# Attention 1 alone: the last values ahead of the last key piece, the output projection next, the values' projection last

## The chip, the cores and the metric

The kernel runs on one core of one Trainium2 chip. The metric is device time in microseconds of one execution; lower is better. The kernel before was timed in three runs.

## The reference

Eight sequences of 128 tokens with 128 features go through four blocks. `D` is 128 and `H` is 16.

```python
c  = mixture(x)                       # shared and picked experts, weighted by a gate
q, k, v = c @ Wq, c @ Wk, c @ Wv      # attention 1: 16 heads of 64
x  = x + softmax(q k^T / 8) v @ Wo + bo
u  = layernorm(x + adapter(x)) * gamma[lang] + beta[lang]
y  = layernorm(u) * ln1_w
u  = u + attention2(y)                # causal, 16 heads of 8
x  = x + u + moe(layernorm(u) * ln2_w)     # 8 experts, the best 2 of each token
```

All of it is float32; only the scores of attention 2 are made from bfloat16 pieces.

## The kernel before

The engines' programs are written out by hand and meet at semaphores. Each engine runs its own list in order, so an instruction that waits holds everything behind it on its engine.

After an opening part for the mixture, 14 steps (0 to 13) run as a pipeline over the sequences, each step in four places `g` (one group of four heads each) and an ending. In step `s` sequence `s+1` is projected to q, k and v (`pn`), sequence `s` gets its scores and softmax (`n1`), sequence `s-1` its weighted values and output projection (`c1`), sequence `s-2` goes through the adapter and both norms (`a`); attention 2 of sequences `s-4` and `s-5` follows (`n2`, `c2`) and the router (`r`). The condition `step < HG` with `HG = 4` picks the steps before attention 2 begins. `c1` exists from step 1, `a` from step 2: so the change reaches steps 1, 2 and 3, and the adapter parts of it steps 2 and 3.

What the parts are on TensorE (PE): `transpose_probs` (L659) turns four normalised probability tiles, `score1` (L641) makes four heads' scores, `project(b, j)` makes a sixth of the projections (j 0 and 1 are q, 2 and 3 the two key pieces, all L623; 4 and 5 the two value pieces, L626), `values1(b, g)` (L674) is probability times values, `output1` (L683) the output projection, `y_transpose` (L705) and `project2` (L710 to L712) the start of attention 2.

The banks of PSUM that order them are these. All six pieces of `project` write one bank, `b_proj`: piece 3 waits until VectorE (DVE) has copied piece 2 (`evac_k`, L1165), piece 4 until it has copied piece 3, and piece 5 until ScalarE (ACT) has copied piece 4 (`evac_v`, L979). The values and the output projection share one bank, `b_out1`: `values1(2)` overwrites what `values1(0)` wrote, so it waits for DVE's copy of the first half:

```python
if g == 2:
    pe.wait_ge(oT_done, 2 * b + 1)     # evac_o(b, 0), L1172
```

`output1` waits for the copy of the second half, `evac_o(b, 1)`. DVE also has the row maxima (`rowmax`, L1149), the reciprocals of the row sums (`inverse`, L1158) that release GpSimd's `normalise` (L442), the norms of the adapter (`standardise`, L1180, then L1270, L1271 and `variance`, L1175 to L1177; `y_s` at L1297), and at the end of a step the copy of y transposed (L1316), `combine` (L1109, L1111) and the addition that gives x2 (L1322).

GpSimd (POOL) normalises the probabilities, makes the reciprocal roots of the variances (`power`, L447), and splits q and k of attention 2 into pieces that SyncE's DMAs carry to DRAM and back.

Of the kernel before, what the change touches and what calls it, by code (L numbers as in the profile page):

```python
# [25 lines left out]
HG = 4  # L26
# [5 lines left out]
def build_program(nc, x, itype, ilang, exp_wi, exp_wo, sh_wi, sh_wo, gate_vecs, gate_w1, gate_w2,  # L32
# [16 lines left out]
    with ExitStack() as ctx:  # L49
# [446 lines left out]
        def _(pe):  # L496
# [190 lines left out]
            def adapter_transpose(a):  # L687
                pe.wait_ge(x2_done, a + 1)
                if a:
                    pe.wait_ge(qk_done, a)  # L690
                    pe.wait_ge(v_done, a)
                nc.tensor.transpose(b_adapt[:, 0:P], x2[:, a, :], ident[:, :]).then_inc(f1_mm, 1)
# [39 lines left out]
            def values2(b, g):  # L732
                m = b * NG + g
                if g == 0 and b:
                    pe.wait_ge(u2_done, b)
                pe.wait_ge(v_done, b + 1)
                pe.wait_ge(pT_done[1], m + 1)
                for j in range(HG):
                    cols = slice(32 * j, 32 * (j + 1))
                    last = mm(b_out2[cols, 0:P], v2[b % 4][:, g * P + 32 * j:g * P + 32 * (j + 1)],  # L740
                              probT[1][m % 4][:, j, :], start=(g == 0), stop=(g == NG - 1))
                last.then_inc(pv_done[1], 1)
# [79 lines left out]
            for step in range(n_steps):  # L822
                pn, n1, c1, a, n2, c2, r = at_step(step)
                if step == 2:
                    gate_in(1)
                for g in range(NG):
                    slot = NG * step + g
                    if c1 is not None:
                        transpose_probs(0, c1, g)
                    if n1 is not None:  # L830
                        score1(n1, g)
                    if a is not None and g == 0:
                        adapter_transpose(a)
                    if pn is not None:
                        project(pn, g)
                    if c1 is not None and g == 2:
                        values1(c1, 0)
                        values1(c1, 1)
                    if slot in up_in_slot:
                        up(up_in_slot[slot])  # L840
                    if slot in down_in_slot:
                        down(down_in_slot[slot])
                    if step == 2 and g == 0:
                        gate_out(1)
                    if c2 is not None:
                        transpose_probs(1, c2, g)
                    if n2 is not None:
                        score2(n2, g)
                    if a is not None and g == 0:
                        adapter_in(a)  # L850
                    if a is not None and g == 1:
                        adapter_out(a)
                    if c2 is not None and g == 2:
                        values2(c2, 0)
                        values2(c2, 1)
                    moe(step, g)
                if c1 is not None:
                    values1(c1, 2)
                    values1(c1, 3)
                if c2 is not None:  # L860
                    values2(c2, 2)
                    values2(c2, 3)
                if pn is not None:
                    project(pn, 4)
                if a is not None:
                    y_transpose(a)
                if c2 == B - 1:
                    output2(c2)
                moe(step, "w")
                if c1 is not None:  # L870
                    output1(c1)
                moe(step, "a")
                if r is not None:
                    z_transpose(r)
                if a is not None:
                    project2(a)
                if pn is not None:
                    project(pn, 5)
                moe(step, "b")
                if r is not None and r % GM == GM - 1:  # L880
                    router(r // GM)
                moe(step, "c")
                if c2 is not None and c2 < B - 1:
                    output2(c2)
                moe(step, "d")
# [148 lines left out]
        def _(dve):  # L1034
# [126 lines left out]
            def evac_k(b, half):  # L1161
                dve.wait_ge(proj_done, 6 * b + 3 + half)
                if b >= 2:
                    dve.wait_ge(scores[0], NG * (b - 1))
                v.tensor_copy(k1[b % 2][:, 4 * half:4 * half + 4, :],  # L1165
                              b_proj[:, :].rearrange("p (c k) -> p c k", c=4)).then_inc(k_evac, 1)

            def evac_o(b, half):
                dve.wait_ge(pv_done[0], NG * b + 2 * half + 2)
                if b:  # L1170
                    dve.wait_ge(wo_done, b)
                v.tensor_copy(oT1[:, 4 * half:4 * half + 4, :], b_out1[:, :]).then_inc(oT_done, 1)  # L1172

            def variance(k, src, done):
                link(v.bn_stats(stat[:, k, :], src))  # L1175
                link(v.bn_aggr(mv[:, k, :], stat[:, k, :]))
                v.tensor_scalar(veps[:, k:k + 1], mv[:, k, 1:2], EPS, None, ALU.add).then_inc(done, 1)  # L1177
# [74 lines left out]
            for step in range(n_steps):  # L1252
# [3 lines left out]
                for g in range(NG):  # L1256
                    slot = NG * step + g
                    if n1 is not None:
                        rowmax(0, n1, g)
                        if g:  # L1260
                            inverse(0, n1, g - 1)
                    if a is not None and g == 0:
                        dve.wait_ge(f1_mm, 5 * a + 1)
                        v.tensor_copy(x2T[:, :], b_adapt[:, 0:P]).then_inc(x2T_done, 1)
                    if pn is not None and g >= 2:
                        evac_k(pn, g - 2)
                    if a is not None and g == 2:
                        dve.wait_ge(rstd_done, 2 * a + 1)
                        standardise(0, xn[:, :], x3[:, :])
                        link(v.tensor_tensor(xg[:, :], xn[:, :], agam[a % 2][:, :], ALU.mult))  # L1270
                        v.tensor_tensor(u_all[:, a, :], xg[:, :], abet[a % 2][:, :], ALU.add).then_inc(u_done, 1)  # L1271
                        dve.wait_ge(u_done, a + 1)
                        variance(1, u_all[:, a, :], var_done)
                    if slot in up_in_slot:
                        relus(up_in_slot[slot])
                    if slot in down_in_slot:
                        job_out(down_in_slot[slot])
                    if step == 2 and g == 0:
                        gate_max(1)
                    if n2 is not None:  # L1280
                        rowmax(1, n2, g)
                        if g:
                            inverse(1, n2, g - 1)
                    if c1 is not None and g == 2:
                        evac_o(c1, 0)
                    if a is not None and g == 1:
                        dve.wait_ge(f1_mm, 5 * a + 3)
                        dve.wait_ge(x2b_done, a + 1)
                        link(v.tensor_tensor(x3[:, :], b_adapt[:, 256:384], x2b[:, :], ALU.add))
                        variance(0, x3[:, :], var_done)  # L1290
                    if step == 2 and g == 1:
                        gate_norm(1)
                    if a is not None and g == 3:
                        dve.wait_ge(rstd_done, 2 * a + 2)
                        standardise(1, yn[:, :], u_all[:, a, :])
                        dve.wait_ge(ld_ffn, 80)
                        v.tensor_tensor(y_s[:, :], yn[:, :], ln1_bc[:, :], ALU.mult).then_inc(y_done, 1)  # L1297
                    if r is not None and g == 1:
                        dve.wait_ge(rstdz_done, r + 1)
                        standardise(2, zn[:, :], u2[:, :])  # L1300
                        v.tensor_tensor(z_s[:, :], zn[:, :], ln2_bc[:, :], ALU.mult).then_inc(z_done, 1)
                    if g == 0 and step in weights_at:
                        router_weights(weights_at[step])
                    moe_adds(step, g)
                if n1 is not None:
                    inverse(0, n1, NG - 1)
                if c1 is not None:
                    evac_o(c1, 1)
                if n2 is not None:
                    inverse(1, n2, NG - 1)  # L1310
# [67 lines left out]
```

## Time and profile before

| | |
|---|---|
| median of three runs | 347.5 us (347.38 to 347.61) |
| profiled execution | 348.27 us |
| its span, first to last instruction | 346.4 us |
| PE busy | 318.7 us, 92% of the span |
| DVE busy | 194.7 us, 56% |
| ACT busy | 192.6 us, 56% |
| POOL busy | 125.1 us, 36% |
| mean granted clock of TensorE | 0.994 |

The profile is of one execution; its span leaves out what lies before the first and behind the last instruction, 1.87 us. A matmul's end is modelled, so where one matmul follows another without a gap, the second's start lies somewhat before the first one's end, and the length of a stage is best read from start to start.

### The profile page before, as it was taken

What the parts mean: (1) busy time and instruction counts of PE and PEld (TensorE: products, weight loads), DVE (VectorE), ACT (ScalarE), POOL (GpSimd) and SP (SyncE); (2) the same over time, 40 slices, a digit from 0 to 9 for tenths busy, and PEclk for the clock granted to TensorE, in tenths of its full rate; (3) what the DMA queues carried; (4) which work ended last, traced back from release to release, by engine and by line L of the source; (5) the groups of instructions that cost most, each with busy time, mean ns of one, the idle gap of its engine ahead of it and who ended that gap; (6) DMA issues with size and microseconds to landing.
All of it is one profiled execution on the core that took longest, in us unless ns stands there. A gap on an engine that the chain in (4) does not pass through costs nothing.

```text
span 346.4 us, 7573 instructions
## 1 busy us (share of the span) xinstructions
PE 318.7 (92%) x2524; PEld 248.3 (72%) x2524; DVE 194.7 (56%) x622; ACT 192.6 (56%) x689; POOL 125.1 (36%) x177
## 2 busy tenths in 40 slices
PE   7999999989999999998999999879898798889896
PEld 7456965764788877776777776658796686769786
DVE  1722225523334494858668586686855776654662
ACT  1221223154673747478596785995858568864132
POOL 3020200001222245456546555567444474243130
PEclk9999999999999999999999999999999899999999
DMA  4996670420006612314141230411304023000000
GB/s 130 288 339 212 165 241 1 137 86 0 2 0 227 123 29 62 82 47 84 32 98 27 60 65 20 107 36 48 70 2 109 7 65 67 0 18 0 3 15 17
DMA packets 51298, 27.05 MB, mean 78 GB/s; under 512 B 26428, under 2 KB 47804, under 8 KB 51132
## 3 DMA queue, kind: packets, MB, share of 16 engines
q1 hardware_dynamic: 50828, 26.49, 28.5%
q8 instruction: 21, 0.34, 0.4%
q14 instruction: 17, 0.14, 0.1%
q10 hardware_dynamic: 432, 0.08, 0.1%
HBM read 21.97 MB, written 3.67 MB: 74 GB/s over the span
## 4 chain that ended last, share of the span: by engine, by line
PE 69%; DVE 13%; ACT 7%; issue 7%; POOL 2%; DMA 1%; DVEq 0%; ACTq 0%
PE bank L623 8%; PE bank L559 6%; PE bank L659 6%; PE bank L805 6%; PE pair L641 5%; PE bank L683 5%; PE bank L573 4%; PE bank L535 4%; PE pair L785 3%; PE bank L539 3%; PE bank L626 3%; PE bank L785 3%; ACT sw L956 2%; DVE eT L1180 2%; PE bank L674 2%
## 5 line engine op out<-in xcount | busy, mean ns | idle before, releaser
L442 POOL TENSOR_TENSOR prob<-prob,rinv 128x512 f32<-128x512 f32 x32 | 33.3, 1042 | 88.0 <-DVE rinv L1158 88.0
L956 ACT ACTIVATE prob<-pair,negmax 128x128 f32<-128x128 f32 x128 | 45.0, 364 | 12.6 <-DVE negmax L1149 12.5
L966 ACT ACTIVATE probT<-bank 128x512 f32<-128x512 f32 x60 | 35.9, 598 | 6.9 <-PE bank L659 6.8
L1149 DVE TENSOR_REDUCE negmax<-pair 128x2 f32<-128x256 f32 x64 | 24.1, 418 | 26.2 <-PE pair L641 25.9
L805 PE MATMUL bank<-hid_all,xTw 128*128 128x128 f32 x256 | 35.2, 283 | 0.0
L805 PEld LDWEIGHTS bank<-hid_all,xTw 128*128 128x128 f32 x256 | 32.6, 196 | 2.3 <-issue 1.1
L985 ACT ACTIVATE xTw<-pair 128x512 f32<-128x512 f32 x18 | 10.8, 598 | 28.1 <-PE pair L785 25.1
L1235 DVE SCALAR_TENSOR_TENSOR sT<-bank,wtok,sT 128x128 f32<-128x128 f32 x64 | 19.3, 343 | 12.3 <-PE bank L805 11.9
L956 ACT ACTIVATION_READ_ACCUMULATOR prob<-pair,negmax 128x1 f32 x128 | 26.0, 203 | 0.0
L442 POOL TENSOR_TENSOR sw<-sw,rinv 128x512 f32<-128x512 f32 x16 | 16.7, 1044 | 21.7 <-DVE rinv L1158 21.5
L979 ACT ACTIVATE v<-bank 128x512 f32<-128x512 f32 x16 | 9.6, 602 | 26.3 <-PE bank L626 26.3
L442 POOL TENSOR_TENSOR ew<-ew,rinv 128x512 f32<-128x512 f32 x16 | 16.7, 1044 | 20.1 <-DVE rinv L1158 20.1
L1060 DVE TENSOR_SCALAR hid_all<-bank 128x512 f32<-128x512 f32 x15 | 10.4, 691 | 24.2 <-PE bank L535 12.2
L641 PE MATMUL pair<-k,q 64*128 64x128 f32 x256 | 22.9, 297 | 0.7 <-ACT prob L956 0.7
L1153 DVE TENSOR_REDUCE negmax<-bank 128x4 f32<-128x512 f32 x24 | 16.5, 689 | 10.8 <-PE bank L729 10.6
L641 PEld LDWEIGHTS pair<-k,q 64*128 64x128 f32 x256 | 16.8, 186 | 8.1 <-issue 5.5
L559 PE MATMUL bank<-hid_all,sw 128*128 128x512 f32 x48 | 21.6, 592 | 0.0
L447 POOL TENSOR_TENSOR rstd<-veps,minus_half 128x1 f32<-128x1 f32 x24 | 13.2, 552 | 20.2 <-DVE veps L1177 20.2
L659 PE MATMUL bank<-ident,prob 128*128 128x128 f32 x112 | 17.7, 281 | 2.1 <-issue 2.1
L785 PE MATMUL pair<-sT,hid_all 128*128 128x256 f32 x72 | 18.9, 390 | 0.3 <-ACT xTw L985 0.3
L626 PE MATMUL bank<-wv_s,cT 128*128 128x512 f32 x32 | 17.1, 615 | 2.0 <-ACT v L979 1.6
L623 PE MATMUL bank<-cT,wk_s 128*128 128x128 f32 x128 | 18.3, 286 | 0.0
(186 smaller groups left out, 738.2 us busy)
## 6 DMA issues: line engine op xcount, KB each, us to landing
ew<-in_L_cond_expert_wi SPq DMA_DIRECT2D x8, 512.0 KB, 4.0
ew<-in_L_cond_expert_wo SPq DMA_DIRECT2D x8, 512.0 KB, 5.7
k_dram<-pieces SPq DMA_DIRECT2D x24, 96.0 KB, 1.7
ew<-q_dram SPq DMA_DIRECT2D x24, 96.0 KB
ew<-k_dram SPq DMA_DIRECT2D x24, 96.0 KB
hid_all<-in_L_ffn_w SPq DMA_DIRECT2D x1, 1024.0 KB, 4.8
ew<-edge SPq DMA_DIRECT2D x4, 224.0 KB
sw<-in_L_cond_share_wi SPq DMA_DIRECT2D x3, 256.0 KB, 5.2
```

Source lines behind the costliest of these rows:

```text
L442: g.tensor_tensor(part, part, rinv[t][b % 2][:, heads].unsqueeze(2).broadcast_to([P, HG, P]), ALU.mult).then_inc(norm_done[t], 1)
L559: last = mm(shared_bank(si)[:, :], swo[:, i, c, :], hid[n % 8][:, :], start=(c == 0), stop=(c == FC - 1))
L623: last = mm(b_proj[:, c * P:(c + 1) * P], w[:, ch * P:(ch + 1) * P], cT[:, b, :], start=True, stop=True)
L626: last = mm(b_proj[:, :], cT[:, b, :], wv_s[:, half * 512:(half + 1) * 512], start=True, stop=True)
L641: last = mm(pair[:, odd, c * P:(c + 1) * P], q1[b % 2][rows, ch, :], k1[b % 2][rows, ch, :], start=True, stop=True)
L659: last = nc.tensor.transpose(probT_bank(t, m)[:, h * P:(h + 1) * P], prob[t][b % 2][:, g * HG + h, :], ident[:, :])
L785: last = mm(hidden_moe(n)[:, c * GM * P:(c + 1) * GM * P], mw1[:, (e * MC + c) * P:(e * MC + c + 1) * P], zT[:, g * GM:(g + 1) * GM, :], s ...
L805: last = mm(moe_bank(k)[:, bb * P:(bb + 1) * P], hM[k % 4][:, (c * GM + bb) * P:(c * GM + bb + 1) * P], mw2[:, e * MC + c, :], start=(c == ...
L956: last = a_(prob[t][b % 2][:, head, :], shown, ACT.Exp, bias=negmax[t][b % 2][:, head:head + 1], accum_out=rowsum[t][b % 2][:, head:head + 1])
L966: a_(probT[t][m % held][:, :, :], probT_bank(t, m)[:, :], ACT.Copy).then_inc(pT_done[t], 1)
L1149: v.tensor_reduce(largest.rearrange("p (c o) -> p o c", o=2)[:, o, :], half_score[:, o, :].rearrange("p (c k) -> p c k", c=2), AX.X, ALU.m ...
L1235: last = v.scalar_tensor_tensor(acc[:, b, :], moe_bank(k)[:, bb * P:(bb + 1) * P], wtok[:, b, e:e + 1], acc[:, b, :], op0=ALU.mult, op1=AL ...
```

## The change

On PE, in steps 1 to 3, `values1(c1, 2)` and `values1(c1, 3)` move from the end of the step to place 3, ahead of the second key piece `project(pn, 3)`; at the end of the step `output1(c1)` comes first, then `y_transpose(a)`, then `project(pn, 4)`, `project2(a)` and `project(pn, 5)`. On DVE, `evac_o(c1, 1)` moves from the end of the step to place 3, ahead of `evac_k(pn, 1)`, and in place 2 `evac_k(pn, 0)` moves behind the adapter's norm. Waits are as they were; the other engines' lists are unchanged.

```diff
@@ tensor, in the loop over g @@
                     if a is not None and g == 0:
                         adapter_transpose(a)
+                    if c1 is not None and g == 3 and step < HG:
+                        values1(c1, 2)
+                        values1(c1, 3)
                     if pn is not None:
                         project(pn, g)
                     if c1 is not None and g == 2:
...
@@ tensor, end of the step @@
-                if c1 is not None:
+                if c1 is not None and step < HG:
+                    output1(c1)
+                elif c1 is not None:
                     values1(c1, 2)
                     values1(c1, 3)
                 if c2 is not None:
                     values2(c2, 2)
                     values2(c2, 3)
+                if a is not None and step < HG:
+                    y_transpose(a)
                 if pn is not None:
                     project(pn, 4)
-                if a is not None:
+                if a is not None and step >= HG:
                     y_transpose(a)
                 if c2 == B - 1:
                     output2(c2)
                 moe(step, "w")
-                if c1 is not None:
+                if c1 is not None and step >= HG:
                     output1(c1)
...
@@ vector, in the loop over g @@
-                    if pn is not None and g >= 2:
+                    if c1 is not None and g == 3 and step < HG:
+                        evac_o(c1, 1)
+                    if pn is not None and (g == 3 or g == 2 and step >= HG):
                         evac_k(pn, g - 2)
                     if a is not None and g == 2:
                         dve.wait_ge(rstd_done, 2 * a + 1)
...
                         variance(1, u_all[:, a, :], var_done)
+                    if pn is not None and g == 2 and step < HG:
+                        evac_k(pn, 0)
                     if slot in up_in_slot:
...
@@ vector, end of the step @@
-                if c1 is not None:
+                if c1 is not None and step >= HG:
                     evac_o(c1, 1)
```

## Rows read from the trace of the kernel before

**Rows 1.** The page's first part: busy us (share of the span) and instructions.
```profile
PE 318.7 (92%) x2524; PEld 248.3 (72%) x2524; DVE 194.7 (56%) x622; ACT 192.6 (56%) x689; POOL 125.1 (36%) x177
```
**Rows 2.** Stretch of step 2: length, busy us by engine, PEclk, DMA share.
```profile
113.36:131.10 17.74, 17.01 (x148) 13.37 (x148) 13.03 (x43) 10.25 (x42) 5.46 (x7) 1.00 0.34 61
```
**Rows 3.** Timeline of PE, end of step 2: start, length, line, operation [idle before].
```profile
123.54 1.16 PE L623 MATMUL bank<-cT,wk_s 128*128 128x128 f32 x8
124.68 1.09 PE L674 MATMUL bank<-probT,v 128*64 128x128 f32 x16
126.09 1.10 PE L626 MATMUL bank<-wv_s,cT 128*128 128x512 f32 x2 [0.32 <-DVE k L1165]
127.03 0.27 PE L705 MATMUL bank<-ident,eT 128*128 128x128 f32 x1
127.71 2.02 PE L683 MATMUL bank<-wo_s,oT 128*128 128x128 f32 x16 [0.41 <-DVE oT L1172]
129.57 0.39 PE L710 MATMUL bank<-yT,ca_s 128*128 128x128 f32 x2
...
130.24 1.02 PE L626 MATMUL bank<-wv_s,cT 128*128 128x512 f32 x2
131.10 0.60 PE L659 MATMUL bank<-ident,prob 128*128 128x128 f32 x4
```
**Rows 4.** Timeline of PE, step 3: second key piece, and first piece of step 4.
```profile
141.18 1.16 PE L623 MATMUL bank<-cT,wk_s 128*128 128x128 f32 x8
...
148.47 0.60 PE L659 MATMUL bank<-ident,prob 128*128 128x128 f32 x4
```
**Rows 5.** Timeline of PE, end of step 0.
```profile
89.76 1.02 PE L626 MATMUL bank<-wv_s,cT 128*128 128x512 f32 x2
91.56 1.10 PE L626 MATMUL bank<-wv_s,cT 128*128 128x512 f32 x2 [0.78 <-ACT v L979]
```
**Rows 6.** Timeline of PE, end of step 1.
```profile
106.76 1.16 PE L623 MATMUL bank<-cT,wk_s 128*128 128x128 f32 x8
107.85 1.09 PE L674 MATMUL bank<-probT,v 128*64 128x128 f32 x16
108.87 1.12 PE L626 MATMUL bank<-wv_s,cT 128*128 128x512 f32 x2
```
**Rows 7.** Timeline of DVE, step 1, first half of the values.
```profile
105.99 0.68 DVE L1172 COPY oT<-bank 128x512 f32<-128x512 f32 x1
```
**Rows 8.** Timeline of DVE, places 2 and 3 of step 2.
```profile
121.25 0.17 DVE L1158 RECIPROCAL rinv<-rowsum 128x4 f32<-128x4 f32 x1
...
122.66 0.29 DVE L1270 TENSOR_TENSOR eT<-eT,agam 128x128 f32<-128x128 f32 x1
...
123.93 0.69 DVE L1172 COPY oT<-bank 128x512 f32<-128x512 f32 x1
124.54 0.75 DVE L1149 TENSOR_REDUCE negmax<-pair 128x2 f32<-128x256 f32 x2
```
**Rows 9.** Timeline of DVE, place 2 of step 3.
```profile
138.63 0.17 DVE L1158 RECIPROCAL rinv<-rowsum 128x4 f32<-128x4 f32 x1
...
141.31 0.69 DVE L1172 COPY oT<-bank 128x512 f32<-128x512 f32 x1
```
**Rows 10.** Timeline of POOL: normalise in step 2, and two later ones.
```profile
121.50 1.04 POOL L442 TENSOR_TENSOR prob<-prob,rinv 128x512 f32<-128x512 f32 x1 [0.80 <-DVE rinv L1158]
...
163.50 1.05 POOL L442 TENSOR_TENSOR ew<-ew,rinv 128x512 f32<-128x512 f32 x1 [0.28 <-DVE rinv L1158]
...
272.36 1.04 POOL L442 TENSOR_TENSOR sw<-sw,rinv 128x512 f32<-128x512 f32 x1
```
**Rows 11.** Timeline of DVE: norms right behind a reciprocal, in step 4 and later.
```profile
163.34 0.32 DVE L1180 TENSOR_SCALAR eT<-sT,mv,rstd 128x128 f32<-128x128 f32 x1
163.69 1.01 DVE L1297 TENSOR_TENSOR eT<-eT,ln_bc 128x128 f32<-128x128 f32 x1
...
272.28 1.20 DVE L1180 TENSOR_SCALAR eT<-sT,mv,rstd 128x128 f32<-128x128 f32 x1
```

## The prediction

> **What bounds the kernel now.** I read the page first: PE is busy for 92% of the span, each other engine for 56% or less [rows 1]. Then the stretches of the steps that the change reaches: in step 2 PE is busy 17.01 of 17.74 us at the full granted clock [rows 2], so there is little under a microsecond to win in it, and PE's list sets its length. Then PE's timeline at the ends of the steps, where the change works. A stage is read from start to start. From the second key piece to the first transpose of the next step, step 2 takes 131.10 - 123.54 = 7.56 us [rows 3] and step 3 148.47 - 141.18 = 7.29 us [rows 4]. Without a wait the same work would take: key piece 1.09 and values 1.02 [rows 6], first value piece 0.94, output projection 1.86, project2 0.67, second value piece 0.86 [rows 3], and the transposition of y 0.17 (its record is 0.27, and records overlap the next by about 0.1): 6.61 us. So 0.95 us of step 2 and 0.68 us of step 3 is waiting; the profile marks 0.32 of it at the first value piece, for the key copy, and 0.41 at the output projection, for the copy of the second half [rows 3]. That is all that the change can take away: 1.63 us. Last I read DVE and POOL in places 2 and 3, because PE's new order asks earlier for DVE's copies.
>
> **Waits removed.** In the new order the output projection follows the key piece (1.09 us), behind which DVE has time for its copy of 0.69 us, and the first value piece follows the output projection (1.86 us), which covers the key copy. Both marked waits go: -0.95 and -0.68 us. In step 1 there is nothing to remove: its pieces follow each other without a gap [rows 6].
>
> **The value pieces, now neighbours.** The second value piece must wait until ACT has copied the first out of the shared bank. Before, output projection and project2 lay between. Step 0 shows the bare pair: 91.56 - 89.76 = 1.80 us from start to start [rows 5], against 0.94 for the piece itself. So 0.86 us is uncovered. Step 1 has no project2: +0.86 us. In steps 2 and 3 project2 covers 0.67 of it: +0.19 us each. If ACT were still busy it would be more, but its exponentials start behind a row maximum that is over two microseconds before that.
>
> **The values, moved up.** values1(2) overwrites the first half, so it waits for DVE's evac_o(0). In step 1 that copy ends at 105.99 + 0.68 = 106.67 [rows 7], before PE is free at 106.76 [rows 6]: no cost. In steps 2 and 3 DVE has the adapter's norm and the key copy ahead of it, in the old order as in the new. In the old order the key piece hid that: evac_o(0) ends at 123.93 + 0.69 = 124.62 [rows 8], values start at 124.68 [rows 3]. In the new order PE is free for the values at 123.54, and what counts is whether DVE's copy comes sooner now that the norm goes ahead of the key copy.
>
> How fast the norm runs then hangs on POOL. The reciprocal at 121.25 [rows 8] releases POOL's normalise at 121.50 [rows 10]; with the key copy gone from between, standardise starts right behind the reciprocal, as it does in step 4. There it starts 0.16 us before POOL's normalise and runs in 0.32, but the next operation, a product of two tensors in SBUF, takes 1.01 instead of 0.29 and ends at 164.70, 0.15 behind POOL's end at 164.55 [rows 10, 11]. In the same order the product of step 2 ends at 121.50 + 1.05 + 0.15 = 122.70. Before it ended at 122.66 + 0.29 = 122.95, so the norm is done only 0.25 us sooner. The DVE was free for evac_o(0) at 123.93; now it is free for the key copy at 123.68, which holds it 0.61 us (the slot of a copy of that shape, 124.54 - 123.93) [rows 8]. evac_o(0) runs from 124.29 to 124.98, and the values start 0.06 later, at 125.04: PE stands for 1.50 us. In step 3 by the same steps: reciprocal at 138.63 [rows 9], POOL 0.25 later, its end at 139.93, product done at 140.08, norm done 0.98 later (123.93 - 122.95) at 141.06 (before: 141.31 [rows 9]), evac_o(0) from 141.67 to 142.36, values at 142.42, PE free at 141.18 [rows 4]: 1.24 us.
>
> The Trainium skill (SBUF — State Buffer, "SBUF: two separate sides") states that VectorE and GpSimd share a pair of ports by an exclusive lock: who starts first has it for the whole instruction, the other blocks fully. By that POOL would be held until standardise ends at 121.66, and the product would end 0.15 us later than in my sum; the trace disagrees in that detail, since POOL's normalise took 1.05 us in that position, as elsewhere. By the page's rule the whole change would come to 350.1 us.
>
> **Bounds of this wait.** At the least, POOL holds nothing: standardise 121.34 to 121.66, then 0.04 and 0.29 for the product, 0.98 for the rest, key copy 0.61, evac_o(0) 0.69, and 0.06: values at 124.33, a wait of 0.79 us (0.53 in step 3). At the most, POOL gets ahead of standardise, as at 272.36, where standardise took 1.20 and ended 0.08 behind POOL [rows 10, 11]; then the norm is no sooner than before and the waits are 1.75 and 1.49. I take the middle, as its row has the same order of instructions.
>
> **Behind the values** nothing else is late in step 2: values end on PE at 126.06, key piece to 127.15, evac_o(1) done at about 126.85 (0.3 in hand), key copy to 127.9, y at about 128.5, its transposition wanted at 129.0 (0.5 in hand). If either cover failed it would cost what is missing beyond that. The row maximum of place 3 moves 0.36 us later and with it the last exponentials, which nobody needs before the next step. x2 is added behind combine, about 1.5 us before the next step's adapter wants it. No moved step issues a DMA; SP's packing waits for POOL's split, which stays as far behind project2 as before, and attention 2 reads the pieces two steps later.
>
> **Sum.** Step 1: +0.86. Step 2: +1.50 + 0.19 - 0.95 = +0.74. Step 3: +1.24 + 0.19 - 0.68 = +0.75. In all +2.35 us. From step 4 on every order is the old one and PE, DVE and ACT wait for each other only, so the shift stays. The profiled execution took 348.27 us, 346.4 of it span; it would take 350.6. The median of the runs lies 0.77 below the profiled one, at 347.5, so the forecast is 347.5 + 2.3 = 349.8 us.
>
> **Rivals.**
> A, the norm is not held by POOL: waits 0.79 and 0.53, steps 2 and 3 come out even (+0.03 and +0.04), and only step 1's pair is lost: 348.4 us. For it: the lower ends are sums of real durations. Against: the 1.01 us of rows 11.
> B, POOL gets ahead of standardise: 0.25 us more in both steps, 350.3 us. For it: the 1.20 us at 272.28. Against: there POOL was not released by the reciprocal but ran on from the operation before, 0.08 us behind standardise.
> C, not slower: evac_o(0) ends before PE wants it in steps 2 and 3 as it does in step 1, so that the removed waits stay removed: 0.86 + 0.19 + 0.19 - 1.63 = -0.39, 347.1 us. It decides from the point where evac_o(0) ends by 123.5 and 141.1; DVE would have to be 1.5 and 1.2 us faster than by my rows, and even the lower bound misses by 0.79 and 0.53.
>
> **How the numbers follow.** Forecast 0.72, A 0.10, B 0.12 (the page's rule lies between it and the forecast), C 0.03, something unseen 0.03. About 0.2%, 0.7 us, is what a measurement of this kernel can tell from no change. A lies at +0.9, so a part of it falls within; C lies within or just beyond. Slower 0.91, same 0.06, faster 0.03. The range reaches to A's and B's times with 0.3 us on the far side of B: 348.4 to 350.6.
>
> **What would show it.** On PE, a wait of about 1.5 us (step 2) and 1.2 us (step 3) for DVE's L1172 ahead of the values, none in step 1; a wait of about 0.8 us for ACT's L979 at the second value piece of step 1; no wait at the output projection. On DVE, standardise of 0.32 and a product of about 1.0 us in steps 2 and 3. I am wrong if the values of step 2 start less than 0.8 us behind the score, or if steps 4 to 13 change in length.

## The result, and the profile after

The changed kernel takes 349.14 us in the median, the kernel before 347.59 in the same set of runs; the ratio is 1.0052 with a 95% interval of 1.0033 to 1.0070, so 1.8 us slower (1.1 to 2.4; the medians themselves lie 1.55 apart). 349.8 was forecast. The profiled execution took 349.70 us, its span 347.8 us (before: 348.27 and 346.4).

The page's first part, as [rows 1]:

```profile
span 347.8 us, 7573 instructions
...
PE 319.6 (92%) x2524; PEld 249.5 (72%) x2524; DVE 195.7 (56%) x622; ACT 192.4 (55%) x689; POOL 124.9 (36%) x177
```

The same number of instructions ran. PE is busy for 0.9 us more over the whole span, all of it behind step 3 (last section). In steps 1 to 3 it is busy for 54.47 of 57.99 us, before for 54.73 of 55.97: what grew there is waiting. The profile's list of waits of PE in steps 1 to 3 (engine and line that waited, for whom, us in total, times, longest) names it:

```profile
PE bank L674 <- DVE oT L1179: 2.5, 2, 1.4
PE bank L626 <- ACT v L986: 0.8, 1, 0.8
```

Lines up to 833 keep their numbers; on DVE and ACT they are 7 to 11 higher (L1172 is now L1179, L979 is L986). The old waits of the output projection and of the first value piece are gone from this stretch. Timeline of PE, changed kernel: end of step 1 (answers [rows 6]), end of step 2 (answers [rows 3]), and the values of step 3:

```profile
106.34 1.09 PE L674 MATMUL bank<-probT,v 128*64 128x128 f32 x16
107.36 1.16 PE L623 MATMUL bank<-cT,wk_s 128*128 128x128 f32 x8
108.36 1.98 PE L683 MATMUL bank<-wo_s,oT 128*128 128x128 f32 x16
110.18 1.02 PE L626 MATMUL bank<-wv_s,cT 128*128 128x512 f32 x2
111.98 1.10 PE L626 MATMUL bank<-wv_s,cT 128*128 128x512 f32 x2 [0.78 <-ACT v L986]
...
123.31 0.71 PE L641 MATMUL pair<-k,q 64*128 64x128 f32 x8
125.40 1.09 PE L674 MATMUL bank<-probT,v 128*64 128x128 f32 x16 [1.37 <-DVE oT L1179]
126.42 1.16 PE L623 MATMUL bank<-cT,wk_s 128*128 128x128 f32 x8
127.42 1.99 PE L683 MATMUL bank<-wo_s,oT 128*128 128x128 f32 x16
129.24 0.27 PE L705 MATMUL bank<-ident,eT 128*128 128x128 f32 x1
129.35 1.02 PE L626 MATMUL bank<-wv_s,cT 128*128 128x512 f32 x2
...
131.15 1.10 PE L626 MATMUL bank<-wv_s,cT 128*128 128x512 f32 x2
132.08 0.60 PE L659 MATMUL bank<-ident,prob 128*128 128x128 f32 x4
...
143.38 1.09 PE L674 MATMUL bank<-probT,v 128*64 128x128 f32 x16 [1.15 <-DVE oT L1179]
```

In step 1 the two value pieces start 111.98 - 110.18 = 1.80 us apart, exactly as the bare pair of step 0 [rows 5]. In step 2 the score at 123.31 is followed by 1.37 us of nothing. DVE's timeline of the changed kernel, and behind it POOL's, show where that comes from (they answer [rows 8, 10]):

```profile
121.62 0.17 DVE L1165 RECIPROCAL rinv<-rowsum 128x4 f32<-128x4 f32 x1
121.71 0.32 DVE L1187 TENSOR_SCALAR eT<-eT,mv,rstd 128x128 f32<-128x128 f32 x1
122.06 1.01 DVE L1279 TENSOR_TENSOR eT<-eT,agam 128x128 f32<-128x128 f32 x1
...
124.05 0.69 DVE L1172 COPY k<-bank 128x512 f32<-128x512 f32 x1
124.66 0.68 DVE L1179 COPY oT<-bank 128x512 f32<-128x512 f32 x1
```

```profile
121.87 1.05 POOL L442 TENSOR_TENSOR prob<-prob,rinv 128x512 f32<-128x512 f32 x1 [0.81 <-DVE rinv L1165]
```

The reciprocal lets POOL start at 121.87; standardise gets through in 0.32, the product behind it takes 1.01 and ends at 123.07, 0.15 us behind POOL's 122.92. Then come the rest of the norm, the key copy, and only then the half copy, which ends at 125.34; PE starts 0.06 later.

Runs of one and the same kernel differ by more than this change is worth: the 29 of the kernel before that were timed with e5 to e8 take 345.9 to 349.4 us, the longer ones at a lower mean granted clock (last section). So the experiments are read by the stretch of steps 1 to 3 as well, from the first transposes of step 1 to the first of step 4 in the timeline of PE, one profile each. Before it is 148.47 - 92.50 = 55.97 us, in the changed kernel 150.06 - 92.07 = 57.99.

| kernel | ratio to before (95%) | steps 1 to 3, us | against before | whole runs at a granted clock of 0.998 or more, us against before (runs) |
|---|---|---|---|---|
| before | 1 | 55.97 | | |
| changed | 1.0052 (1.0033 to 1.0070) | 57.99 | +2.02 | +2.1 (9) |
| e1, new order in steps 2 and 3 | 1.0043 (1.0008 to 1.0078) | 57.20 | +1.23 | +1.1 (3) |
| e2, new order in step 1 | 1.0026 (0.9997 to 1.0055) | 56.78 | +0.81 | +0.6 (5) |
| e3, half copy ahead of key copy | 1.0026 (0.9996 to 1.0057) | 56.86 | +0.89 | +0.8 (5) |
| e4, POOL not beside the norm | 0.9999 (0.9965 to 1.0033) | 56.52 | +0.55 | +0.5 (4) |
| e5, both copies ahead of the norm | 0.9997 (0.9964 to 1.0030) | 55.91 | -0.06 | -0.1 (4) |
| e6, and second half copy ahead of row maximum | 0.9967 (0.9937 to 0.9997) | 54.58 | -1.39 | -1.4 (5) |
| e7, PE's part alone | 1.0263 (1.0205 to 1.0322) | 65.32 | +9.35 | none |
| e8, PE's old order, copies first | 0.9986 (0.9960 to 1.0012) | 54.70 | -1.27 | -1.3 (1) |

The last column sets the median of such runs against that of the kernel before, 346.0 us in both sets of experiments (14 and 9 runs; the changed kernel's own set has no clock on record for the kernel before). It follows the stretches to within 0.2 us, so the stretches of single profiles can be trusted to about that.

### The profile page after: what moved, and what is told of

Its sections match the earlier page's. It is cut to its first block, busy times and chain, and to the rows that moved or that the text cites. A ratio compares the mean times of both kernels' runs of the same rounds, so it can differ in the third digit from the quotient of the medians.

```text
span 347.8 us, 7573 instructions
## 1 busy us (share of the span) xinstructions
PE 319.6 (92%) x2524; PEld 249.5 (72%) x2524; DVE 195.7 (56%) x622; ACT 192.4 (55%) x689; POOL 124.9 (36%) x177
## 4 chain that ended last, share of the span: by engine, by line
PE 72%; DVE 9%; ACT 7%; issue 6%; DMA 2%; POOL 2%; SPq 1%; DVEq 0%; ACTq 0%
PE bank L623 9%; PE bank L659 7%; PE bank L559 6%; PE pair L641 6%; PE bank L805 6%; PE bank L683 4%; PE bank L573 4%; PE bank L535 4%; PE bank L626 4%; PE bank L674 3%; PE pair L785 3%; PE bank L539 3%; PE bank L785 3%; ACT sw L963 2%; ACT ew L963 2%
## 5 line engine op out<-in xcount | busy, mean ns | idle before, releaser
L986 ACT ACTIVATE v<-bank 128x512 f32<-128x512 f32 x16 | 9.6, 602 | 27.7 <-PE bank L626 27.7
L674 PE MATMUL bank<-probT,v 128*64 128x128 f32 x256 | 18.4, 288 | 2.5 <-DVE oT L1179 2.5
```

Source lines behind the costliest of these rows:

```text
L674: last = mm(b_out1[odd * DH1:(odd + 1) * DH1, (ch % 4) * P:(ch % 4 + 1) * P], v1[b % 2][:, head * DH1:(head + 1) * DH1], probT[0][m % 4][: ...
```

## The experiments

**e1 and e2: the terms apart.** The same diff with the condition `1 < step < HG` (e1), or `step < 2` (e2), in place of `step < HG`.

> The new order in steps 2 and 3 only; step 1 keeps the old one. My theory has three separate terms: neighbouring value pieces in step 1 (+0.78 us in the profile of the changed kernel), and in steps 2 and 3 the wait of the values for DVE's first half copy less the waits removed (+0.57 and +0.61). So 1.2 us slower than the kernel before (about 348.7 beside 347.5), step 1 as long as before from its last transposes to the first of step 2, steps 2 and 3 with the waits of 1.4 and 1.2 us unchanged. Rival (the loss of step 1 only feeds the later waits, as ACT and DVE run late from there): with step 1 mended the waits of steps 2 and 3 shrink too and the kernel is within 0.5 us of before.

> The new order in step 1 only. Theory: +0.8 us against before (348.3 beside 347.5), all of it a wait of PE for ACT's copy of the first value piece, 1.80 us from start to start of the two pieces; steps 2 and 3 as before, with their 0.3 and 0.4 us waits. Rival (x2 is added 1 us earlier in step 1, so step 2 wins back what step 1 loses): no change, 347.5.

Timeline of PE, e1 in the first fence, e2 in the second:

```profile
124.71 1.09 PE L674 MATMUL bank<-probT,v 128*64 128x128 f32 x16 [1.41 <-DVE oT L1179]
142.69 1.09 PE L674 MATMUL bank<-probT,v 128*64 128x128 f32 x16 [1.15 <-DVE oT L1179]
```

```profile
111.91 1.10 PE L626 MATMUL bank<-wv_s,cT 128*128 128x512 f32 x2 [0.78 <-ACT v L986]
126.39 1.10 PE L626 MATMUL bank<-wv_s,cT 128*128 128x512 f32 x2 [0.32 <-DVE k L1172]
128.01 2.02 PE L683 MATMUL bank<-wo_s,oT 128*128 128x128 f32 x16 [0.41 <-DVE oT L1179]
```

With step 1 mended the waits of steps 2 and 3 are as long as before it was mended (1.41 and 1.15 beside 1.37 and 1.15); with only step 1 changed, step 2 keeps its old waits. +1.23 and +0.81 add up to 2.04, beside 2.02 for both. Both rivals fall: no step feeds or repays another.

**e3: the half copy ahead of the key copy**, both still behind the norm, in steps 2 and 3 on DVE.

```diff
+                    if c1 is not None and g == 2 and 1 < step < HG:
+                        evac_o(c1, 0)
                     if pn is not None and g == 2 and step < HG:
                         evac_k(pn, 0)
...
-                    if c1 is not None and g == 2:
+                    if c1 is not None and g == 2 and not 1 < step < HG:
                         evac_o(c1, 0)
```

> The changed kernel, but in steps 2 and 3 DVE takes the first half copy ahead of the key copy, both behind the norm. Theory (the values wait for that copy and nothing else): the wait falls by the key copy's 0.61 us in each step, to about 0.8 and 0.6, and the kernel gains 1.2 us on the changed one: 0.75 us slower than before. Rival (what is lost runs through the row maximum of place 3 and ACT's last exponentials, which stay where they are): PE's wait only moves to a later place and the time stays 2.0 us above before.

```profile
124.65 1.09 PE L674 MATMUL bank<-probT,v 128*64 128x128 f32 x16 [0.77 <-DVE oT L1179]
142.07 1.09 PE L674 MATMUL bank<-probT,v 128*64 128x128 f32 x16 [0.55 <-DVE oT L1179]
```

These are the values of steps 2 and 3 in PE's timeline. Each wait is 0.60 us shorter, one copy's slot, and the stretch 57.99 - 56.86 = 1.13 us. Row maximum and exponentials kept their place in the lists, so the loss did not run through them.

**e4: POOL kept away from the norm.** DVE gives the reciprocal that releases the normalise only behind the norm, in steps 2 and 3.

```diff
                         rowmax(0, n1, g)
-                        if g:
+                        if g and not (g == 2 and 1 < step < HG):
                             inverse(0, n1, g - 1)
...
+                    if g == 2 and 1 < step < HG:
+                        inverse(0, n1, 1)
                     if pn is not None and g == 2 and step < HG:
                         evac_k(pn, 0)
```

> The changed kernel, but in steps 2 and 3 the reciprocal of place 1 goes behind the norm on DVE, so that POOL's normalise does not run beside the norm. Theory (the product of two tensors is held by POOL's normalise): standardise 0.32, the product 0.29 instead of 1.01, the norm done 0.7 us sooner, PE's waits 0.75 and 0.55 instead of 1.45 and 1.23, 0.6 us slower than before (1.4 less than the changed kernel). Rival (the product is slow because it reads what standardise has just written): it stays at 1.01, the waits and the time stay, 2.0 us slower than before.

Timeline of DVE of e4, step 2, and in the second fence its values on PE:

```profile
121.55 0.34 DVE L1187 TENSOR_SCALAR eT<-eT,mv,rstd 128x128 f32<-128x128 f32 x1
121.92 0.29 DVE L1279 TENSOR_TENSOR eT<-eT,agam 128x128 f32<-128x128 f32 x1
```

```profile
124.59 1.09 PE L674 MATMUL bank<-probT,v 128*64 128x128 f32 x16 [0.69 <-DVE oT L1179]
```

The product reads what standardise has just written, as before, and takes 0.29. So it was POOL's normalise that held it, for 1.01 - 0.29 = 0.72 us in each step. The waits fall to 0.69 and 0.42, the stretch to +0.55.

**e5 and e6: the new PE order with the copies in time.** Step 1 keeps the old order. In place 2 of steps 2 and 3 DVE takes key copy, half copy, norm (e5); e6 also puts the reciprocal and the second half copy of place 3 ahead of the row maximum.

```diff
+                    if pn is not None and g == 2 and 1 < step < HG:
+                        evac_k(pn, 0)
+                    if c1 is not None and g == 2 and 1 < step < HG:
+                        evac_o(c1, 0)
                     if a is not None and g == 2:
                         dve.wait_ge(rstd_done, 2 * a + 1)
...
```

and in e6, ahead of everything else of place 3:

```diff
+                    early = g == 3 and 1 < step < HG
+                    if early:
+                        inverse(0, n1, 2)
+                        evac_o(c1, 1)
                     if n1 is not None:
                         rowmax(0, n1, g)
-                        if g:
+                        if g and not early:
                             inverse(0, n1, g - 1)
...
```

> The new order on PE in steps 2 and 3 (step 1 old); DVE takes the key copy and the first half copy of place 2 both ahead of the norm, the rest of DVE's new order stays. Theory: the first half copy is done 0.4 us before PE wants it, so the values do not wait; but the norm now ends later, the row maximum of place 3 and the second half copy come behind it, and the output projection waits about 0.6 us: step 2 0.3 us and step 3 0.05 us shorter than before, 347.1 beside 347.5. Rival (any order with the values ahead of the key piece loses): still at least 1 us slower than before.

> As the one above, and in place 3 of steps 2 and 3 DVE takes the reciprocal and the second half copy ahead of the row maximum. Theory: neither the values nor the output projection wait, only the second value piece (0.2 to 0.3 us): step 2 0.9 and step 3 0.6 us shorter than before, 346.0 beside 347.5 (ratio 0.9957). The row maximum comes 0.75 us later and ACT's last exponentials with it, which this theory holds to be harmless. Rival (those exponentials set the end of the step, through ACT's copies of the value pieces): the gain is eaten, 347.5.

In e5 the values of steps 2 and 3 don't wait, and the output projection does, on PE:

```profile
126.08 2.02 PE L683 MATMUL bank<-wo_s,oT 128*128 128x128 f32 x16 [0.51 <-DVE oT L1179]
143.55 2.02 PE L683 MATMUL bank<-wo_s,oT 128*128 128x128 f32 x16 [0.50 <-DVE oT L1179]
```

The mechanism was as expected; the gain of 0.35 us was not there: the stretch is 55.91, no change. The expectation left out the second value piece, which waits 0.28 us as in the changed kernel: 0.51 + 0.28 - 0.95 = -0.16 us in step 2 and 0.50 + 0.28 - 0.68 = +0.10 in step 3 are what was measured. In e6 that wait is gone too. Step 2 of e6 on PE, then on DVE:

```profile
122.99 1.09 PE L674 MATMUL bank<-probT,v 128*64 128x128 f32 x16
124.01 1.16 PE L623 MATMUL bank<-cT,wk_s 128*128 128x128 f32 x8
125.01 2.02 PE L683 MATMUL bank<-wo_s,oT 128*128 128x128 f32 x16
...
128.28 0.39 PE L712 MATMUL bank<-ca_s,yT 128*128 128x128 f32 x2
128.78 1.10 PE L626 MATMUL bank<-wv_s,cT 128*128 128x512 f32 x2
```

```profile
121.87 0.69 DVE L1179 COPY oT<-bank 128x512 f32<-128x512 f32 x1 [0.34 <-PE bank L674]
122.48 0.34 DVE L1187 TENSOR_SCALAR eT<-eT,mv,rstd 128x128 f32<-128x128 f32 x1
122.85 0.29 DVE L1285 TENSOR_TENSOR eT<-eT,agam 128x128 f32<-128x128 f32 x1
...
124.20 0.66 DVE L1179 COPY oT<-bank 128x512 f32<-128x512 f32 x1
```

The half copy ends at 122.56, before PE's score ends at 122.99, and the norm behind it runs when POOL has finished. Only the second value piece still waits: it starts 0.50 us behind the last product of project2 instead of 0.22. The stretch is 1.39 us shorter than before, 1.5 were expected; the ratio is 0.9967 (0.9937 to 0.9997), the median 345.48 beside 347.46. The later exponentials cost at most the 0.1 us that is missing. This version beats both kernels: its five runs at a granted clock of 0.998 or more take 344.6 to 344.9 us, the nine of the kernel before 345.9 to 346.1.

**e7: PE's part of the change alone**, DVE's list as before.

> The change on PE alone; DVE keeps the order of before in all steps. Theory: the values wait 1.15 us in step 2 (the norm is no later than before and the half copy lies right behind it), less than with DVE's part; but the second half copy stays at the end of the step, behind the key copy, the norm of y and the last reciprocal, and the output projection waits for it about 1.6 us in step 1 and 2.2 in steps 2 and 3. About 7 us slower than before, 354.5. Rival (DVE's part is what costs, as it puts the norm ahead of the key copy): faster than the changed kernel, under 349.

PE's timeline in step 2, and in the second fence a stretch behind it (length, busy us by engine, PEclk, DMA):

```profile
126.72 1.09 PE L674 MATMUL bank<-probT,v 128*64 128x128 f32 x16 [1.06 <-DVE oT L1179]
...
131.03 3.35 PE L683 MATMUL bank<-wo_s,oT 128*128 128x128 f32 x16 [2.12 <-DVE oT L1179]
```

```profile
132.00:134.00 2.00, 2.00 (x12) 2.00 (x11) 0.00 (x0) 0.00 (x0) 0.00 (x0) 0.50 0.00 0
```

The waits came as expected (values 1.06 in step 2, output projection 1.54 in step 1 and 2.12 in steps 2 and 3), so DVE's part is what makes PE's part bearable, and the rival falls. The time was missed: +9.35 instead of about +7. For some 3 us after the long wait the granted clock was at half (1.2 GHz), and the output projection went from 131.03 to the transposition of y at 134.17, 3.14 us instead of 1.86; with the next two pieces (0.21 and 1.12 instead of 0.11 and 0.86) that is 1.6 us. The other 0.7 us are my rough sum.

**e8: is PE's new order needed at all?** PE's order of before, but y is transposed behind the output projection and project2 goes behind the last value piece, in steps 2 and 3; DVE takes key copy, half copy, norm in place 2 and reciprocal, key copy, row maximum, second half copy in place 3.

```diff
@@ tensor, end of the step @@
                 if c1 is not None:
                     output1(c1)
+                if a is not None and 1 < step < HG:
+                    y_transpose(a)
...
+                if pn is not None and 1 < step < HG:
+                    project(pn, 5)
                 if a is not None:
                     project2(a)
...
```

> The order of before on PE (key piece, values, value piece, output projection), with y transposed behind the output projection and project2 behind the last value piece, in steps 2 and 3; DVE takes in place 2 key copy, half copy, norm, and in place 3 reciprocal, key copy, row maximum, second half copy, norm of y. Theory: pieces that share a bank are then never neighbours and every copy has a stage of PE to hide it; waits of 0 to 0.2 us are left: step 2 0.8 and step 3 0.5 us shorter than before, 346.2. That is as fast as the best with PE's new order, so PE's new order is worth nothing by itself. Rival (taking the values up is what frees the end of the step): no better than before, 347.5.

The stretch is 54.70 us, within 0.12 of e6, and the profile names no wait of PE in it. So the time was to be had with the old sequence of values and key piece; what pays is DVE's order together with the two moves at the end of PE's step. The ratios, 0.9986 (0.9960 to 1.0012) and 0.9967, don't tell the two apart. Why the first of these moves is needed can be read from step 2 of e8, on PE and then on DVE:

```profile
125.17 1.13 PE L626 MATMUL bank<-wv_s,cT 128*128 128x512 f32 x2
126.34 2.02 PE L683 MATMUL bank<-wo_s,oT 128*128 128x128 f32 x16
```

```profile
126.49 0.29 DVE L1309 TENSOR_TENSOR eT<-eT,ln_bc 128x128 f32<-128x128 f32 x1
```

y is ready at 126.78. Had its transposition kept its place ahead of the output projection, which starts at 126.34, PE would have stood for some 0.4 us more: an estimate from these rows. DVE's order alone, with PE's list untouched, was not run.

## Why the prediction was right, and where its sizes were off

- **Value pieces as neighbours.** Forecast +0.86 in step 1; the wait is there, 1.80 us from start to start, and e2 gives +0.81 for it alone. In steps 2 and 3 the second piece starts 0.50 us behind the last product of project2 instead of 0.22, so 0.28 us each where 0.19 was forecast.
- **The values wait for the half copy.** Forecast 1.50 and 1.24 us from the end of the score. Measured: a score's slot is 0.64 us (122.90 to 123.54 in the kernel before), so in step 2 PE is free at 123.31 + 0.64 = 123.95, and the values start at 125.40: 1.45. In step 3 1.23. e3 shows that DVE's place for that copy sets it.
- **POOL's hold on the product.** Forecast standardise 0.32, product about 1.0; measured 0.32 and 1.01 in both steps, and 0.29 once e4 took POOL away. Rival A (no hold, 348.4) falls with that. So does B: standardise was not overtaken.
- **The rule of the lock.** By the Trainium skill (SBUF — State Buffer, "SBUF: two separate sides") POOL would have had to wait for standardise; its normalise again took 1.05 us from 0.16 behind standardise's start. That the product, which has two inputs in SBUF, is held until POOL ends (it ends 0.15 us behind) agrees with what the Trainium skill says there; that POOL is held does not show in its record, as forecast from [rows 10, 11].
- **Rival C** (not slower): not in the changed kernel. Its condition, the half copy done before PE wants it, was then built in e6, and there the sign turns.
- **The removed waits** are gone as forecast: no wait at the output projection, none at the first value piece.
- **The step that was mis-sized** is the sum of the tail: I forecast +0.86, +0.74 and +0.75 us for steps 1 to 3, 2.35 in all, and they came to +0.79, +0.62 and +0.61, 2.02 in all. I priced each piece by its slot ahead of another neighbour. In step 2 of the changed kernel the key piece, now ahead of the output projection, takes 127.42 - 126.42 = 1.00 us, not 1.09; the first value piece, ahead of project2, 0.86, not 0.94; the transposition of y 0.11, not 0.17; the output projection 1.82, not 1.86: 0.27 us less, of which the longer last piece (0.93, not 0.86) and the longer wait ahead of it give back 0.16. With the values' wait 0.05 shorter that is 0.16 us in step 2, but the part of the step ahead of the values came out 0.05 longer. In step 3 the same terms make 0.12 us; in step 1 key piece and output projection take 0.13 less and the last piece 0.07 more. Together that is 0.29 of the missing 0.33 us.
- **A side remark that missed.** POOL's split was to stay as far behind project2 as before. It starts 131.94 - 130.65 = 1.29 us behind the start of the last product, before 130.93 - 130.02 = 0.91. The profile names no wait of PE that comes from it in steps 1 to 3.
- **"From step 4 on the shift stays."** The rest takes 197.9 us before and 197.7 after. That these two agree is in part chance: one stretch at the lower clock lies in the first and two in the second (last section), and the bare length of that rest varies by more than the difference. The runs at a granted clock of 0.998 or more are the better witness: the whole kernel is 2.1 us slower in them, steps 1 to 3 are 2.02. The forecast of 349.8 rests on the median of before, a mix of clocks, so how close it comes to 349.14 is in part luck.

## What to carry to other kernels

When work is moved ahead on the bounding engine, look at which copy it waits for and where that copy stands in the other engine's list: here moving the values up won nothing until DVE's copies were moved ahead of its norm, and then 1.4 us; e8 had 1.3 us without moving them. Pieces that share one PSUM bank should not become neighbours: here the pair cost 0.8 us bare and 0.3 us behind a stage of 0.67. A norm in SBUF was cheap here only while POOL was not normalising: the same product took 0.29 or 1.01 us.

## What the runs showed of the hardware

The rest of the kernel, from step 4 to the end, takes 196.2 us in the profiles of e2, e5 and e6, whose granted clock is 1.00 throughout, and 197.4 to 198.0 us in those of before, e1, e3, e4 and e8, where it is 0.994 or 0.995 in the mean because of a stretch at the lower of the two levels (1.2 GHz). It lies between 272 and 278 us in before, e3, e4 and e8 and between 308 and 312 in e1. The changed kernel has two such stretches, between 224 and 230 and between 276 and 280 us, and takes 197.7 at 0.990. PE had done the same work up to there in the kernel before, where the clock fell, and in e2, where it did not: the stretches from 271 to 277 us of both, by length, busy us and PEclk:

```profile
271.00:273.00 2.00, 0.63 (x16) 0.25 (x16) 1.60 (x4) 2.00 (x11) 1.88 (x3) 1.00 0.00 0
273.00:275.00 2.00, 1.26 (x13) 1.13 (x7) 1.76 (x7) 1.98 (x7) 0.91 (x2) 0.72 0.00 0
275.00:277.00 2.00, 2.00 (x11) 2.00 (x11) 0.81 (x3) 0.26 (x1) 0.54 (x1) 0.50 0.00 0
```

```profile
271.00:273.00 2.00, 0.63 (x14) 0.27 (x17) 1.61 (x5) 2.00 (x11) 1.89 (x3) 1.00 0.00 0
273.00:275.00 2.00, 1.27 (x16) 1.00 (x17) 1.97 (x7) 1.98 (x9) 0.91 (x2) 1.00 0.00 0
275.00:277.00 2.00, 1.88 (x16) 1.67 (x15) 1.55 (x7) 0.50 (x1) 1.13 (x2) 1.00 0.00 0
```

PE is busy 0.63 and 1.26 of 2 us in one, 0.63 and 1.27 in the other; in the first the clock falls, in the second it stays. In these profiles it costs 1.2 to 1.8 us, about as much as this whole change; single runs of the kernel before at a mean clock of 0.990 take 347.5 to 349.4 us, those at 0.998 or more 345.9 to 346.1 (the set of e5 to e8). That is why a stretch of one profile told these kernels apart better than ratios of whole runs. What decides between the two was not tried.
